# The up bank of a mixture-of-experts layer: product on VectorE straight from the bank, in place of a ScalarE copy and a GpSimd product

**Trace summary.** How to read it: one execution, slowest core, us unless ns; L and a number is a source line. 1 busy time by engine, 2 the same in 40 slices (tenths; PEclk the granted TensorE clock), 3 DMA queues, 4 the chain that set the end, 5 groups by cost and what they waited for, 6 DMA issues and landing times. The chain is left out here.

```text
span 3143.1 us, 29372 instructions
## 1 busy us (share of the span) xinstructions
PE 2609.8 (83%) x8784; PEld 1417.0 (45%) x8784; DVE 1883.2 (60%) x3513; ACT 1345.7 (43%) x2833; POOL 1307.9 (42%) x1229
## 2 busy tenths in 40 slices
PE   2888988897888988888888988889788898889654
PEld 1444544454444544454444544445444554445312
DVE  3333478635785358744686457863587546764485
ACT  3333355343544345433554435543454435444341
POOL 0333356332563327533473425633275334643241
PEclk9888988897888979889897989889798898879855
DMA  6002000201002010020001100020100200001000
GB/s 265 21 14 79 28 21 14 71 13 35 14 14 72 11 35 21 7 79 26 21 14 54 33 31 21 14 72 11 35 21 7 79 25 21 14 26 57 5 0 3
DMA packets 34836, 110.21 MB, mean 35 GB/s; under 512 B 3169, under 2 KB 12385, under 8 KB 33761
## 3 DMA queue, kind: packets, MB, share of 16 engines
q1 hardware_dynamic: 34656, 108.08, 10.2%
HBM read 97.45 MB, written 10.62 MB: 34 GB/s over the span
## 5 line engine op out<-in xcount | busy, mean ns | idle before, releaser
L1310 POOL TENSOR_SCALAR work<-work 128x128 f32<-128x128 f32 (+3 forms) x512 | 382.0, 763 | 507.9 <-DVE work L1120 507.9
L1337 POOL TENSOR_TENSOR work<-work 128x512 f32<-128x512 f32 x264 | 338.5, 1282 | 510.0 <-ACT work L901 483.0
L828 ACT ACTIVATE work<-bank,work 128x128 f32<-128x128 f32 (+3 forms) x512 | 266.9, 524 | 593.6 <-DVE work L1112 591.0
L560 PE MATMUL bank<-work 64*128 64x128 f32 (+3 forms) x1024 | 496.0, 571 | 15.7 <-ACT work L828 15.0
L1112 DVE TENSOR_REDUCE work<-bank 128x1 f32<-128x128 f32 (+3 forms) x512 | 237.9, 486 | 347.2 <-PE bank L561 346.9
L1211 DVE TENSOR_TENSOR work<-work,bank 128x512 f32<-128x512 f32 x256 | 175.9, 687 | 450.0 <-PE bank L683 450.0
L1295 POOL TENSOR_TENSOR work_b<-work_b 128x512 f32<-128x512 f32 x256 | 300.4, 1185 | 190.6 <-ACT work_b L787 101.0
L1011 DVE TENSOR_TENSOR_SCAN work_b<-work_b 128x512 f32<-128x512 f32 x256 | 351.1, 1372 | 38.8 <-ACT work_b L795 25.4
L392 PE MATMUL bank<-xT_h_a,workr 128*128 128x512 f32 x784 | 329.6, 420 | 0.0
L1303 POOL TENSOR_TENSOR work<-work 128x512 f32<-128x512 f32 x128 | 227.8, 1780 | 230.5 <-DVE work L1106 230.1
L575 PE MATMUL bank<-ident_r,work 128*128 128x128 f32 x1280 | 203.1, 293 | 118.6 <-ACT work L836 109.6
(11 more groups left out here) (208 smaller groups left out, 4368.3 us busy)
## 6 DMA issues: line engine op xcount, KB each, us to landing
workr<-wqk_split SPq DMA_DIRECT2D x64, 512.0 KB, 3.3
workr<-wg_low SPq DMA_DIRECT2D x24, 704.0 KB, 4.3
work<-in_wd SPq DMA_DIRECT2D x24, 704.0 KB, 4.1
workr<-wu_low SPq DMA_DIRECT2D x32, 512.0 KB, 3.6
wqk_split<-workr SPq DMA_DIRECT2D x16, 256.0 KB, 10.8
work<-in_wg SPq DMA_DIRECT2D x1, 2112.0 KB, 16.4
work<-in_wu SPq DMA_DIRECT2D x1, 2112.0 KB, 21.4
wg_low<-workr SPq DMA_DIRECT2D x2, 1056.0 KB, 4.1
```

Source lines behind the costliest of these rows:

```text
L560: mm(o, q_rot[r, p % 2, rows], k_rot[r, p % 2, 0:N], start=True, stop=False)
L828: ac(prob[:, n % 2, PROB_OFF[qb]:PROB_OFF[qb] + N], o[:, c0:c0 + N], ACT.Exp, bias=nmax[:, un % 8:un % 8 + 1], accum_out=rsum[:, un % 8:un ...
L1310: Q.tensor_scalar(a, a, rinv[:, c:c + 1], 0.0, ALU.mult, ALU.add).then_inc(sem["norm_done"], 1)
L1337: Q.tensor_tensor(hid[:, j % NHID, :], sg[:, j % 2, :], su, ALU.mult).then_inc(sem["act1_done"], 1)
```

**Timings so far.**

- time before, median of three runs: 3185.03 us
- span of the profiled execution: 3143.1 us
- TensorE matmuls (PE) busy: 2609.8 us (83%)
- VectorE (DVE) busy: 1883.2 us (60%)
- ScalarE (ACT) busy: 1345.7 us (43%)
- GpSimd (POOL) busy: 1307.9 us (42%)
- mean granted TensorE clock: 0.860

**Reference program.**

```python
def _moe_forward(hidden_states, gate_w, gate_bias, eg_w, eu_w, ed_w, sg_w, su_w, sd_w):
    ...
    shared = jax.nn.silu(x @ sg_w.T) * (x @ su_w.T) @ sd_w.T
    logits = x @ gate_w.T
    scores = jax.nn.sigmoid(logits) + gate_bias
    group_scores = scores.reshape(T, G, E // G).max(axis=-1)
    _, sel_groups = lax.top_k(group_scores, TG)
    ...
    topk_w, topk_i = lax.top_k(masked_scores, K)
    topk_w = topk_w / (topk_w.sum(axis=-1, keepdims=True) + 1e-08)
    comb = jnp.zeros((T, E), x.dtype).at[jnp.arange(T)[:, None], topk_i].add(topk_w)
    h = jax.nn.silu(jnp.einsum('th,eih->eti', x, eg_w)) * jnp.einsum('th,eih->eti', x, eu_w)
    routed = jnp.einsum('eti,ehi,te->th', h, ed_w, comb)
    return (shared + routed).reshape(B, S, H)
```

**Patch.** VectorE multiplies the up bank, as it stands in PSUM, by `sg` (the silu of the gate) into `hid`. The ScalarE copy into `su`, the tile `su`, its semaphore and the GpSimd product are gone. The next up matmuls now wait for the product (`act1_done`) and not for the copy (`u_kept`). On VectorE the product of tile `j` comes ahead of the weighting of tile `j - 5`, inside the loop that follows `route()`.

```diff
@@ -662,7 +661,7 @@
                             pe.wait_ge(sem["wg_low_in"], 16 * (j // WCH + 1))
                         mm3(bk[j % 2][:, :], wg_h[:, c], wg_l[:, c], laneA.xT_h[:, :], laneA.xT_l[:, :]).then_inc(sem["g_made"], 1)
                         if j:
-                            pe.wait_ge(sem["u_kept"], j)
+                            pe.wait_ge(sem["act1_done"], j)
                         if j % WUCH == 0:
                             pe.wait_ge(sem["wu_low_in"], 16 * (j // WUCH + 1))
                         lo = slice(j % WUCH * P, (j % WUCH + 1) * P)
@@ -895,10 +894,6 @@
                                 act.wait_ge(sem["act1_done"], j - 1)
                             act.wait_ge(sem["g_made"], j + 1)
                             ac(sg[:, j % 2, :], bk[j % 2][:, :], ACT.Silu).then_inc(sem["silu_done"], 1)
-                            if j >= 1:
-                                act.wait_ge(sem["act1_done"], j)
-                            act.wait_ge(sem["u_made"], j + 1)
-                            ac(su, bk[2][:, :], ACT.Copy).then_inc(sem["u_kept"], 1)
                         step_b(j - B0)
                     if A:
                         act.wait_ge(sem["down_made"], NJ)
@@ -1201,6 +1196,14 @@
                             ins = V.tensor_tensor(c4[:, :, 1, :], comb[:, t, :].rearrange("p (g e) -> p g e", e=16), c4[:, :, 0, :], ALU.subtract)
                         ins.then_inc(sem["comb_ask"], 1)
 
+                    def gated(j):
+
+                        dve.wait_ge(sem["silu_done"], j + 1)
+                        dve.wait_ge(sem["u_made"], j + 1)
+                        if j >= NHID:
+                            dve.wait_ge(sem["down_made"], j - NHID + 1)
+                        V.tensor_tensor(hid[:, j % NHID, :], bk[2][:, :], sg[:, j % 2, :], ALU.mult).then_inc(sem["act1_done"], 1)
+
                     def weighted(j):
 
                         if j == 1:
@@ -1260,6 +1263,8 @@
                     if A:
                         route()
                     for j in range(NJ + LD):
+                        if A and j < NJ:
+                            gated(j)
                         if A and 1 <= j - LC < NJ:
                             weighted(j - LC)
                         step_b(j - B0)
@@ -1328,15 +1333,6 @@
                             normalise(n + 1)
                         slot(3 * n + 2)
 
-                    def gated(j):
-
-                        pool.wait_ge(sem["silu_done"], j + 1)
-                        pool.wait_ge(sem["u_kept"], j + 1)
-                        if j >= NHID:
-                            pool.wait_ge(sem["down_made"], j - NHID + 1)
-                        Q.tensor_tensor(hid[:, j % NHID, :], sg[:, j % 2, :], su, ALU.mult).then_inc(sem["act1_done"], 1)
-
-
                     if B:
                         power(laneB)
                     if x_src is not None:
@@ -1355,8 +1351,6 @@
                         power(laneA)
                         power(laneA)
                     for j in range(NJ + LD):
-                        if A and j < NJ:
-                            gated(j)
                         if B and j == B0 + 23:
                             power(laneB)
                         if x_next is not None and j == NEXT:
```

More of the change, by code:

```diff
@@ L147, in layers_kernel @@
         sg = piece(2, S)
-        su = piece(S)
         hid = piece(NHID, S)
@@ L302, in layers_kernel @@
             s_made max_done exp_done rinv_done norm_done pt_made pt_kept pv_made o_h_done o_l_done wo_made
-            x0_used lg_made lg_exp comb_turned comb_ask combT_done g_made u_made silu_done u_kept act1_done c_made hid_done down_made
+            x0_used lg_made lg_exp comb_turned comb_ask combT_done g_made u_made silu_done act1_done c_made hid_done down_made
             xz_made xin_done sz_done conv_done u_done xp_made bc_done dt_made xs_done sp_exp sp_w1 sp_ln delta_done
```

**Estimate beforehand.** TensorE was taken to bound the expert layer. Turning 7.6 us late plus 1.5 for the clock gave 9 us per batch, 73 us over eight batches, added to 3185 us: 3257 us, range 3225 to 3284.

**Outcome.** Run time went up by 1.2%.

The changed kernel took 3225.41 us (median of 4 runs, 3202.86 to 3230.24), the kernel before 3182.36 us in the same comparison: a ratio of 1.0117, with a 95% interval of 1.0076 to 1.0159. A second comparison, with more runs, gave 3225.16 against 3160.9 us, a ratio of 1.0185 (1.0129 to 1.024); it is told with the experiments. The change makes the kernel 1 to 2% slower. The ratios in this document are those on record; they are not the quotients of the medians printed beside them. They go by fast runs alone: of the 19 runs of the kernel before that four of the experiments share, two (3194 and 3196 us) count as slow and are left out, while the medians are of all.

A forecast was written before the change was run, and what follows sets the result against it.

The forecast's parts named there:

- In the steady layer the product fits on VectorE and changes nothing: Steady expert layer: VectorE is busy 14.84 of 45 us, so a 0.69 us product per tile fits at no cost.
- Up of tile 1 starts 9.2 us later: Start of the expert layer: up matmuls wait for routing and first product, starting at 620.0 instead of 610.79.
- Six groups of up matmuls take 9.4 us: Start of the layer, from 620.0 to 629.4: five periods of 1.7 us and a last group of 0.9.
- The clock drops in the stall, 1.5 us per turn: Start of the layer: TensorE idles some 9 us, its clock drops, three slow periods add 0.5 us each.
- 9 us per batch, 73 us: Loss at the start of each batch's expert layer, never won back; eight batches make 73 us.
- the forecast of 9.1: Loss per turn at the layer's start: turning of the routing weights 7.6 us late, plus 1.5 for the clock.
- The time of 3257 us: Whole kernel: predicted time, slower by 2.3%; chance of slower 0.93.
- The routing doesn't hold the products up, 3168 us: Rival at the layer's start: pairs shrink from 2.06 to 1.7 us, saving 17 us; chance of faster 0.03.

**Why the prediction was right in direction and mechanism, and too large in size.**

Here the ramp is the start of the expert layer, from the routing's large reciprocal to the turning of the routing weights; the stream is what follows, to the last down projection, and the rest is what is left of a turn.

- **The cause.** The change is slower because VectorE can't take the first product until its routing is done, and there is one up bank: TensorE stops ahead of the up matmuls of tile 1, for about 7 us in each of the eight turns. The ramp grew from 13.8 to 21.7 us. This is shown from both sides. With the first six products set between the steps of the routing, all of them still on VectorE, the kernel took 3154.0 against 3163.5 us. With TensorE alone held until the routing was done, and every product on its old engine, it took 3231.6 against 3163.5 us.
- **"In the steady layer the product fits on VectorE and changes nothing": right.** TensorE is busy for 45.00 of 45 us at a clock of 1.00 before and after, and the streams sum to 768.0 us before and 766.0 us after. With only tiles 0 to 5 of 33 put back on the old path, the whole loss was gone (3164.4 against 3163.5 us).
- **"Up of tile 1 starts 9.2 us later": the step that failed, by its size.** It starts 9.87 us after the reciprocal (629.49 - 619.62) where it started 2.76 us after it (610.79 - 608.03), 7.1 us later. The prediction took the routing's length of 11.1 us over from the trace before, but the change also empties GpSimd, and the routing took 9.2 us: the scalar add went from 0.94 to 0.17 us and the four casts from 1.61 to 0.50 us. With six of the old GpSimd products back it took 11.1 us again. This is 2 us per turn, 15 us in eight. The Trainium skill, "SBUF — State Buffer", section "Who interferes with whom", says that GpSimd has only a port pair that it shares with VectorE, that scalar adds and casts within SBUF may take that pair, and that the one that comes second waits for the whole instruction of the other. The traces agree: before, GpSimd's product ran from 614.86 to 616.15 and the add, issued at 615.24, ended at 616.18. The maxima and reductions that ran beside a product kept their length.
- **"Six groups of up matmuls take 9.4 us": a little small.** With the stall filled by 26 matmuls, and so without a drop of the clock in them, they took 639.01 - 629.12 = 9.9 us, 1.8 us per tile and not 1.7.
- **"The clock drops in the stall, 1.5 us per turn": right, and a little small.** The stall was 7.0 us, not some 9, and the clock dropped all the same. The granted clock of the ramp was 0.71, and from up of tile 1 to the turning it took 11.8 us where 9.4 + 1.5 were forecast. With the stall filled the clock was 0.94 and the ramp 19.8 us, 1.9 us shorter, though the stall ended at the same place. The Trainium skill, "TensorE: Matmul & The Clock Gate", section "What's actually happening", gives idle as the state of 1.2 GHz and activity as what brings 2.4 GHz. The trace of the changed kernel agrees: behind the idle time, the last two matmuls of up of tile 1 start 0.43 us apart; by tile 4 the same two start 0.23 us apart. The filled kernel took 3193 us in all, 32 us less than the changed one's 3225, where its eight ramps are only 14 us shorter; where the other part comes from is open.
- **"9 us per batch, 73 us": the sum was 60 us.** In the turn shown, the late start took 2.1 us off the forecast of 9.1, and the six groups and the clock added 0.5 and 0.4: 7.9 us. The eight ramps give 61.7 us and the streams give back 1.9 us. That 60 us is what these two parts account for, not a proven total: the shortest whole turn grew by 6.8 us, from 368.6 to 375.4, and not by the ramp's 7.7.
- **The time of 3257 us: too high also by the baseline.** The forecast was added to 3185 us. In 19 and in 11 further runs the kernel before had medians of 3163.5 and 3160.9 us. The rest of a turn lasts from about 257 to about 267 us for the same work, with a granted clock of 0.84 in the short and 0.80 in the long ones, so each can move a run by up to 10 us. The medians lay 43 us apart in the first comparison and 64 us apart in the larger one (ratios 1.0117 and 1.0185), and 60 us are read from ramps and streams; the changed kernel's median was 3225 us in both. So the first comparison differs by high runs of the kernel before, and not by low ones of the changed kernel. Why they were high is not shown: all four took 3179 us or more, as only 5 of 30 later ones did, so that chance alone is unlikely if runs are independent, and their chip isn't on record. The two ratios' intervals, 1.0076 to 1.0159 and 1.0129 to 1.024, overlap, so that the true loss is larger than the first one isn't proven either.
- **"The routing doesn't hold the products up, 3168 us": did not happen** with the products behind the routing. Set between its steps they came out no faster than before by more than the interval (0.994 to 1.0018).

**What to carry to other kernels.**

Moving work from an idle engine to one that also is not full is safe only if it is also free at the moments at which the work comes due: look for the longest stretch of other work in the new engine's program order, and for how many buffers the producer has meanwhile (here one bank against 9 us). If the move is wanted, weave the moved pieces into that stretch. When the move empties GpSimd, don't carry VectorE's durations over from the old trace, and judge a difference of 1% only by runs enough to average the levels that a stage's clock falls on.

**What the runs showed of the hardware beside that.**

- Turns of different make-up ended up equally long. Before, the start of the layer (reciprocal to turning), the tiles that follow and the rest of the turn took 13.8, 97.4 and 257.4 us in one turn, 368.66 us in sum; with tiles 0 to 5 on the old path the parts were 13.8, 99.1 and 255.8 us and the sum 368.68 us; with the first six products set between the steps of the routing 14.0, 97.1 and 257.5 us, sum 368.63 us. The changed kernel and the one with its stall filled by matmuls had nearly the same shortest turn, 375.4 and 375.3 us, though the start of the layer is 1.9 us shorter in the second. So a microsecond won in one part may not show in the turn, and the rests of the turns may sum to 20 us more in one profile than in another (1810 and 1831 us here) with the same instructions in them. The Trainium skill, "TensorE: Matmul & The Clock Gate", section "What's actually happening", says that how many matmuls run at the low clock differs from run to run of one kernel, with the phase of the clock's control. No run here shows the phase; that the rests of one execution take from 257 to 267 us goes the same way.
- A VectorE instruction beside a GpSimd product took up to 5 times its length (0.17 to 0.94 us), while VectorE's weighting products, with an operand in PSUM, took 0.69 us on average with GpSimd's products beside them and 0.68 us without.
